# The first four steps: group of images loaded ahead of weights, statistics spread over gaps, next k and v ahead of the folds

## What was changed

Images 1 to 3 are loaded ahead of expert 0's weights. The channel statistics of images 4 to 7 move from the end of step 0 to just behind x1 of step 0; those of images 8 to 15 move from the end of step 1 to two places in it, four each. The copy that takes the transposed gate biases out of PSUM moves from step 0 to step 2. On TensorE, k and v of image t+1 are issued near the end of step t for t = 0 to 3, ahead of the step's last folds; the first fold half of a step moves from its start to behind the out product (in step 0 to behind k and v), the other halves to behind k and v.

```diff
             load_images(0)
+            load_images(1)
             load_expert(0)
-            load_images(1)
...
# VectorE, step(t, p)
                 if t + 1 < len(GN):
                     group_variance(*GN[t + 1], t + 1)
+                if t == 1:
+                    channel_stats(GN[3][0], GN[3][0] + 4)
...
                     group_scales(*GN[t + 1], t + 1)
+                if t == 0:
+                    channel_stats(*GN[2])
+                if t == 1:
+                    channel_stats(GN[3][0] + 4, GN[3][1])
...
                 if t + 2 < len(GN):
-                    channel_stats(*GN[t + 2])
                     channel_moments(*GN[t + 2], t + 2)
...
-                if at_step(t, 0):
+                if t == 2:
                     dve.wait_ge(s["bgvT_mm"], 1)
                     dve.tensor_copy(bgvT[:], MX[1][:, 0, 0:4 * E]).then_inc(s["bgvT_ok"], 1)
...
# TensorE
+            def keys_values(b, q):
+                done(pe, s["xn_ok"], b + 1)
+                done(pe, s["x1_ok"], b)
+                for k in range(TPB):
+                    mm = pe.matmul(W[1][:, k * (C + KD):(k + 1) * (C + KD)], xn[q][:, k * P:(k + 1) * P],
+                                   wkv, start=True, stop=True)
+                mm.then_inc(s["kv_mm"], 1)
...
-                b, q = t, p
-                if live(b):
-                    (the same matmuls)
+                if live(t) and (t == 0 or t > RAMP):
+                    keys_values(t, p)
...
-                for e in folds(t)[:1]:
-                    fold(e, 0)
...
                 maxima(4)
-                for e in folds(t)[:1]:
-                    fold(e, 1)
                 exps(0)
...              (the out product of image t)
-                for e in folds(t)[1:]:
-                    fold(e, 0)
+                for e in folds(t)[:1]:
+                    if t > 0:
+                        fold(e, 0)
...
                 maxima(7)
+                if t < RAMP:
+                    keys_values(t + 1, o)
+                for e in folds(t)[:1]:
+                    if t == 0:
+                        fold(e, 0)
+                    fold(e, 1)
                 for e in folds(t)[1:]:
+                    fold(e, 0)
                     fold(e, 1)
                 for e in folds(t):
                     fold_bias(e)
```

## The computation

```python
x = x + conv_block(_gn(x))            # q, k, v = 1x1 convs; vk = v k^T; out = vk q; gamma*out + input
t = _to_tokens(x)
t = t + attn(_ln_t(t))                # 8 heads of 16, softmax(q k^T / 4) v, then Wo
# experts: probs = softmax(xf @ router_w + router_b); top 2
h = einsum('td,edh->teh', xf, w1) + b1
gated = silu(einsum('teh,ehf->tef', h, wg) + bg) * (einsum('teh,ehf->tef', h, wv) + bv)
y = einsum('tef,efd->ted', gated, w2) + b2
t = t + einsum('ted,te->td', y, gates)
```

## Where the time went without the edit

| what | value |
|---|---|
| median of three runs | 473.87 us |
| profiled execution, its own time | 475.24 us |
| span of the profile | 473.4 us |
| TensorE matmuls busy | 377.5 us, 80% |
| VectorE busy | 308.6 us, 65% |
| ScalarE busy | 262.3 us, 55% |
| GpSimd busy | 226.2 us, 48% |
| mean granted TensorE clock | 0.927 |
| 0 to 7.8 us: TensorE / VectorE / ScalarE busy | 0.56 / 3.37 / 2.18 us |
| 7.8 to 13.1 us | 1.30 / 5.07 / 0.39 us |
| 13.1 to 24.8 us | 11.04 / 4.45 / 4.01 us |
| 24.8 to 36.8 us | 9.34 / 7.05 / 5.80 us |
| 36.8 to 47.5 us | 9.19 / 4.72 / 5.79 us |
| 47.5 to 59.5 us | 10.53 / 7.62 / 4.95 us |

### One profiled run, no edit

How to read it: one execution, slowest core, us unless ns; L and a number is a source line. 1 busy time by engine, 2 the same in 40 slices (tenths; PEclk the granted TensorE clock), 3 DMA queues, 4 the chain that set the end, 5 groups by cost and what they waited for, 6 DMA issues and landing times.

```text
span 473.4 us, 9570 instructions
## 1 busy us (share of the span) xinstructions
PE 377.5 (80%) x2688; PEld 266.9 (56%) x2688; DVE 308.6 (65%) x1075; ACT 262.3 (55%) x662; POOL 226.2 (48%) x317
## 2 busy tenths in 40 slices
PE   1887886999999999999788872059889898988765
PEld 1444553665656555555554541049777777777665
DVE  6355665799999999999988755515454545445313
ACT  2254474698887888877745541034445455455303
POOL 5123222336666656666654446304555555456510
PEclk9999998899999999999977765569999999999979
DMA  8836349034443432444430001442222222211168
GB/s 264 274 113 196 80 127 286 20 87 124 124 125 92 114 103 82 113 123 125 112 99 19 14 23 40 118 106 80 78 84 74 73 87 73 85 45 46 40 220 330
DMA packets 43220, 52.30 MB, mean 110 GB/s; under 512 B 8208, under 2 KB 35760, under 8 KB 43024
## 3 DMA queue, kind: packets, MB, share of 16 engines
q1 hardware_dynamic: 38208, 40.97, 31.0%
q0 software_dynamic: 4544, 9.38, 6.1%
q10 hardware_dynamic: 416, 1.33, 0.9%
HBM read 33.70 MB, written 19.76 MB: 113 GB/s over the span
## 4 chain that ended last, share of the span: by engine, by line
PE 28%; DVE 22%; ACT 19%; issue 14%; DMA 6%; SPq 4%; POOL 2%; another core or an unknown queue 2%; DVEq 2%; ACTq 1%; POOLq 0%
ACT prob L602 4%; DVE gT L1087 3%; PE EX L1141 3%; PE PV L1153 3%; PE MX L1131 3%; DVE mneg L905 3%; ACT rest L748 2%; PE W L1384 2%; DMA prob<-res 2%; DVE yb L1095 2%; PE EX L1374 2%; PE W L1374 2%; PE PV L1374 2%; DVE pickd L890 1%
## 5 line engine op out<-in xcount | busy, mean ns | idle before, releaser
L905 DVE TENSOR_REDUCE mneg<-MX 128x2 f32<-128x512 f32 x128 | 85.1, 682 | 8.0 <-PE MX L1131 7.4
L602 ACT ACTIVATE prob<-EX 128x512 f32<-128x512 f32 x128 | 71.0, 597 | 19.5 <-PE EX L1141 17.8
L527 POOL DMA_INDIRECT slots<-rows,dest x64 | 63.3, 988 | 33.4 <-DVE dest L894 20.2
L1141 PE MATMUL EX<-qst,kst 99*128 99x256 bf16 x256 | 50.2, 297 | 9.7 <-ACT prob L602 4.5
L1384 PE MATMUL W<-w2s,gT 128*128 x312 | 44.0, 284 | 15.2 <-DVE yb L1095 7.8
L1131 PE MATMUL MX<-kst,qst 96*128 96x256 bf16 x256 | 51.5, 287 | 2.8 <-DVE mneg L905 1.6
L1384 PEld LDWEIGHTS W<-w2s,gT 128*128 128x128 f32 x312 | 38.2, 191 | 26.1 <-issue 25.5
L588 POOL DMA_INDIRECT res<-ys,xt x36 | 34.7, 964 | 25.1 <-issue 12.8
L1374 PE MATMUL EX<-xT,Ae 128*128 128x256 f32 x156 | 41.0, 386 | 0.0
L1079 DVE COPY Ae<-A 128x512 f32 x39 | 16.8, 432 | 34.5 <-PE PV L1374 14.5
L1141 PEld LDWEIGHTS EX<-qst,kst 99*128 99x128 bf16 x256 | 22.3, 105 | 29.9 <-ACT prob L602 16.6
(11 more groups left out here) (190 smaller groups left out, 847.6 us busy)
## 6 DMA issues: line engine op xcount, KB each, us to landing
qk_parts<-parts SPq DMA_DIRECT2D x16, 384.0 KB
qst<-qk_parts SPq DMA_DIRECT2D x16, 192.0 KB
kst<-qk_parts SPq DMA_DIRECT2D x16, 192.0 KB
xt<-slots SPq DMA_DIRECT2D x18, 130.0 KB, 2.1
qst<-qk_parts SPq DMA_DIRECT2D x16, 128.0 KB
kst<-qk_parts SPq DMA_DIRECT2D x16, 128.0 KB
X<-res SPq DMA_DIRECT2D x4, 512.0 KB, 6.8
prob<-res SPq DMA_DIRECT2D x4, 512.0 KB, 7.5
```

What stands on the lines that cost most here:

```text
L527: pool.indirect_dma_start(out=slots, out_offset=bass.IndirectOffsetOnAxis(ap=dest[q][:, n, k:k + 1], axis=0), in_=rows[q][:, n, k, :], in_ ...
L602: act.activation(prob[:, h, :, :], EX[h % 2][:], ACT.Exp, scale=SCALE).then_inc(s["ex_ok"], 1)
L905: dve.tensor_reduce(mneg[p][:, 2 * pair:2 * pair + 2, k], MX[c % 2][:], AX.X, ALU.max, negate=True).then_inc(s["mx_ok"], 1)
L1141: mm = pe.matmul(EX[h % 2][:, k, :], stack(kst, b, h, k * P, P, QROWS), stack(qst, b, h, rows=QROWS), start=True, stop=True)
```

## Timing with the edit

The kernel now needs 0.69% more time.

The changed kernel is slower: 478.01 us median against 474.20 us for the kernel before on the same chips (32 runs each), a ratio of 1.0069 with a 95% interval of 1.0049 to 1.0088, that is 2.3 to 4.2 us. Ratios and intervals are taken from fast executions alone, none over 1.5% above the fastest of its kernel, so they are not the quotients of the medians. The forecast was 472.4 us.

A forecast was written before the change was run, and what follows sets the result against it. The first four steps, 60 of 473 us, were taken as bound by a relay between engines with TensorE nearly full; -1.4 - 0.5 + 0.4 = -1.5 us gave 472.4 us, range 470.2 to 474.5.

The forecast's parts named there:

- Step 0: Stretch up to the next group means: x1 some 3 us earlier, folds still to pass, net -1.4 us.
- the slow rate of the first two: First two fold halves, 2.06 and 1.50 us against 1.02 later: 1.5 us claimed to leave the stretch.
- the idle time between short matmuls: Relay to x1: TensorE waiting for ScalarE and VectorE comes in, about 1.0 us.
- the early fold of expert 2: Expert 2's first fold truly leaves the stretch before the next group means, 0.9 us.
- its strongest way to a slower kernel: Gaps between first matmuls keep TensorE slow for all four folds, 4 x 0.95 us more, about 475.5 us; slower overall 0.15.
- Step 1: Four channel statistics fill a VectorE hole, four (1.35 us) delay image 1's normalized tokens: net -0.5 us.
- Step 3: Fold ahead of a 1.03 us wait moves where TensorE is full, +0.9; token work gives back 0.5: net +0.4 us.
- "about 0.5" of token work: Token work that the early x1 lets slip into gaps of the full stretch gives back about 0.5 us.
- k and v of image 4: Four matmuls, estimated 0.5 us, enter the full TensorE stretch and leave the one behind it: 0.
- Behind step 3: Steps after the first four should merely shift, with no further change.

## Afterwards

### Why the prediction was wrong

The main cause of the measured outcome: taking expert 0's folds out of the short products that lead to x1 left TensorE idle for 0.65 and 0.52 us between them. It then stayed at its half rate until after 23 us instead of until about 18 us, and all four folds of step 0 (halves of the products of two experts' weights), stacked behind x1, ran mostly at that rate: 5.58 us. The token transposes of step 1, the first work that needs step 0, came at 26.76 instead of 24.86 us. With nothing but two filler matmuls in those gaps the folds took 3.58 us and the transposes came at 24.91; with the fold order of step 0 alone put back they came at 24.72. A smaller second cause is in step 3: +1.2 us.

Point by point:

- **Step 0, forecast -1.4 us, measured +1.9.** This is the step that failed. The forecast took 1.5 us off because "the slow rate of the first two" folds would leave the stretch. A slow rate isn't a property of the first folds: it belongs to the clock and stays with whatever runs until the clock rises. Three passes of 512 columns were slow before, five of eight after, so half rate cost the folds 2.0 us (5.58 against 3.58) instead of 1.5; it also cost the out product, the transposes of x1 and k and v of image 1, which took 1.19, 0.69 and 1.33 us against 0.60, 0.38 and 0.76. x1 did come earlier (2.07 us, forecast 3), the idle time between short matmuls was about as estimated (1.2 us, forecast 1.0), and the early fold of expert 2 (0.86 us) did leave; all that was smaller than the rate.
- **Step 0, the rest of it.** k and v of image 1, which the forecast called new in this stretch, stood in it before too, at 22.36 us. The forecast had named this course as its strongest way to a slower kernel, with 475.5 us; its own terms (473.87 + 3.8 - 1.5) give 476.2. The chance of 0.15 for slower was low for a course that needs only the gaps which the forecast itself had counted. Even with the gaps filled the stretch from the group means of images 1 to 3 to the transposes is only as long as before (11.72 against 11.74 us), so in no profile here did moving the folds of step 0 behind x1 gain anything.
- **Step 1, forecast -0.5, measured -0.51.** Right: four channel statistics (1.40 us) moved into a hole of VectorE, at 27.53 us, the other four, at 33.70, delayed image 1's token statistics, and TensorE's wait moved from the group means (2.10 us before, 0.82 after) to the normalized tokens (0.76).
- **Step 3, forecast +0.4, measured +1.2.** The mechanism was right (a fold moved from ahead of a 1.03 us wait into a full stretch), the size wrong. The "about 0.5" of token work that should slip into gaps had no row behind it: TensorE waited for VectorE's maxima exactly as before, 0.35 us. And k and v of image 4, which the forecast had booked as 0, cost nearly their full 0.49 us on the way in, up to the bias product that closes the step's folds, and gave only 0.15 back behind it: from the bias product to the transposes of image 3 it is 4.85 us (59.09 to 63.94) against 5.00 before (56.32 to 61.32), and the matmul at 62.60 between them had waited 0.31 us for nothing that the profile shows. With step 3 alone put back the stretch between the transposes of images 2 and 3 was 13.75 instead of 14.95 us.
- **Behind step 3, forecast no change.** Borne out by this pair of profiles: +2.62 us at image 3, +2.50 at image 15, +2.4 in the span. The part from the transposes of image 15 to the end differs far more from one profile to another, from 238.9 to 247.4 us over eight profiles, so a single profile can't show a change of 1 us there.
- **The loads.** Images 1 to 3 ahead of expert 0's weights changed nothing that the profile shows: the group means of step 0 start at 13.00 us instead of 13.12, and no fold waits for its weights.

The Trainium skill, in "TensorE: Matmul & The Clock Gate", section "What's actually happening", says that the halved clock is the default of the matmul array and that activity releases it. The trace agrees in that the kernel begins slow and turns fast: a pair of 256-column passes (the q product, the same matmul one step later) takes 1.06 us at 14.35 and 0.60 us at 28.73.

### What to carry to other kernels

While TensorE is still at half rate, big independent matmuls between the links of a relay are less in the way than they look: they delay the relay (here x1 by 2.07 us) but bridge its waits, and moving them out can cost more in rate than it saves in latency. Before moving such work, ask at which rate it would run in its new place, and what fills the old one. And work that runs ahead of a fixed wait is free as long as it fits; behind the wait the same work can cost its full length (here 0.86 us for a fold of step 3).

### What the runs showed of the hardware

- Pauses of half a microsecond mattered before the clock had risen. In a run with four filler matmuls ahead of the group means of images 1 to 3 and none in the relay, TensorE was busy from 7.72 to 12.43 us, then idle 0.57 us, and still at half rate at 23 us, with two more such pauses between (0.65 and 0.52). The eight profiles fall into two groups. In the four where TensorE had no such pause from the group means at 13 us up to the rise (the kernel before and the changed one with the folds of step 0 put back, with those of steps 0 and 3 put back, and with the gaps filled) the full rate came at 18.2, 18.6, 19.7 and 19.9 us. In the four with both pauses it came at 23.1, 23.7, 23.8 and 24.1 us, and the transposes started at 26.5 to 26.9 us. Each execution is one sample, and only one of the eight has the gaps filled without the folds moved back.
- Once up, the rate mostly survived longer pauses: 2.10 us ahead of the group means of images 8 to 15, at 36.57 us, in the kernel before. In the kernel with filled gaps it fell after 0.83 and 0.76 us of idle time, and TensorE ran at half rate for 3.4 us from 37.0 us; with steps 0 and 3 put back the same happened. The changed kernel and four more profiles had the same two pauses and did not fall.
- The granted clock column doesn't show the half rate of the beginning. Busy time by engine in stretches of the changed kernel, granted clock third from the end:

```profile
13.00:18.50 5.50, 4.29 (x12) 2.00 (x12) 1.88 (x10) 1.43 (x4) 0.86 (x1) 1.00 1.10 344
18.50:23.60 5.10, 5.05 (x9) 2.81 (x10) 2.63 (x16) 1.01 (x3) 0.89 (x2) 1.00 0.45 135
```

  The column reads 1.00 while a pair of 256-column passes takes 1.06 us. In the kernel before a pair of the same width (the out product) takes 1.06 us at 81.66, behind an idle time of 3.67 us, and there the column reads 0.50:

```profile
81.20:86.30 5.10, 5.04 (x22) 4.17 (x23) 1.67 (x4) 1.75 (x3) 0.00 (x0) 0.50 0.25 76
```

  The clock records kept in the traces begin only with the rise, at 18.2 us in the kernel before and 23.8 in the changed one, and the column reads 1.00 ahead of the first record. So near the start the rate has to be read from the length of equal matmuls. The Trainium skill, in "TensorE: Matmul & The Clock Gate", section "Seeing it yourself", warns that recorded clock events have been seen to be unreliable on trn2. These traces show no such fault: the first pass of 512 columns that takes 0.59 us starts at 18.29 in the kernel before and the first pair of them at 23.86 in the changed one, as the records say.
- The wait for the row maxima's load in step 5 differed from one profile to the next with the same work ahead of it: TensorE idled 3.67 us in the kernel before, 3.83 in the changed one, 2.13 with step 3 put back and 1.88 with filled gaps. So single profiles differ by up to 2 us there, and which part the first four steps have in it is not shown.
